# A vision tower on one core: bias rows cut to one partition, and five pieces of work moved around the first attention

## The chip, the cores and the metric

The kernel runs on one NeuronCore of a Trainium2 chip. The metric is the device time of one execution in microseconds (us). The core has TensorE (PE, with its weight loads shown as PEld), VectorE (DVE), ScalarE (ACT), GpSimd (POOL) and SyncE (SP), which here issues every DMA. Each engine works through its own list of instructions in order; between engines only semaphores order the work.

## The reference, cut to what matters

Sixteen images of 3 x 96 x 96 are cut into 36 patches each, 576 tokens of width 64. Four layers follow, each an attention part and a feed-forward part, both of the form `h = layernorm(h + part(h))`. What the change touches is the embedding, the first attention, and weights used later:

```python
h = einsum('bnk,ek->bne', patches, W) + b                     # token embedding
x = layernorm(h) * ln_w + ln_b                                # L0 attention
u, v, base = silu(x @ Wu + bu), silu(x @ Wv + bv), silu(x @ Wbase + bbase)
q, k = rope(base * q_w + q_b), rope(base * k_w + k_b)
kernel = square(relu(q @ k.T / 1024 + bias))
h = layernorm(h + u * (kernel @ v) @ Wo + bo)
```

Then come a top-1 mixture of experts, a linear recurrence (LRU) with a top-2 mixture, a max-plus attention with 8 keys kept and a top-2 mixture, and a plain attention with a mixture chosen by the largest gate.

## The kernel before, in words

Everything stays in SBUF. Activations lie as [128, 288]: partitions 0 to 63 are the features of the first 288 tokens, 64 to 127 those of the second 288 (HALF = 288, TOK = 576). PSUM is used by banks: ZA and ZB are pairs of banks for products, G a pair for gates and statistics, YB the accumulator of the residual stream (`psY`), MB for small things. A layer norm is a chain of engines: ScalarE squares psY (L767), TensorE sums by products with `mean` (`variance`, L376), ScalarE takes the root, VectorE the reciprocal (L939), TensorE broadcasts it (L383), VectorE multiplies (L944). The mean needs no work there, as all weights that write to psY have their rows centred beforehand: `centre_rows` (L926 to L931) is one `tensor_reduce` into `row_sums` and one `scalar_tensor_tensor` that subtracts the mean in place, with a wait between them. Its two lines are L929 and L931; the largest centring, of lru_c1 to b2_2 (20 groups of 64 columns on 128 partitions), is written out at L1054 and L1060 instead, with the product u_ctx (L1057) between its halves.

There is no planner: the order on each engine is written by hand.

SyncE (L244 to L268) issues the loads in the order tok weights, six patches, constants, weight groups a0, cen and f0, bconsts (bfloat16 constants), selectors, and the rest.

GpSimd fills constants (L299 to L304, the third fill is `ones`), computes the angle of the LRU, and then waits at L319 in `gates32(0)` (L297), which turns the first gates to float32 as soon as VectorE has them. Behind it come the tables of the LRU (L322 to L342, `lru_tab`), and then two copies, L344 (64 x 2304 bfloat16 into KB) and L347 (56 x 640 into QB), which need bconsts and are needed by the attention of layer 2 (L609).

TensorE has `idle(n, bank)` (L369): n products of 128 x 512 bfloat16 zeros whose results nobody reads. They stand in its list ahead of waits. The start is L474 to L489: six idle products, a wait for `ones` and for the tok weights, two bias products for v (L479, `ones` times `bv_row` spread over 4 x 128 columns), a wait for the centred rows (`rows_c`), the token bias (L482), and 24 instructions for six patches (L487). A float32 product is two MATMUL instructions. In the first attention (L493 to L538) the list is: projections, `idle(8)`, wait for the rotated queries, `idle(4)`, the residual product (L516, by L396) after waits for `silu_u` and `hp`, wait for the keys, query-key products (L520), the bias row bo (L524), `idle(2)`, wait for the kernel matrix, context products (L530), `idle(4)`, wait for u_ctx, and Wo (L536), which ends the accumulation.

VectorE centres tok_w, tok_b, then Wo and bo_row (L1019 to L1023), rotates queries (L1035 to L1038) and keys (L1040 to L1043), forms the kernel matrix (L1046, L1048), does the first half of the large centring (L1054), u_ctx (L1057) and the second half (L1060). ScalarE computes the two SiLUs of base, four scaled copies qp, qs, kp, ks (L812), the SiLUs of v and u, then squares.

In `bv_row`, `tok_b_row` and `bo_row` only partition 0 holds values; the other 127 rows of the packed weights are zero, so a product over 128 rows with a `ones` of 128 rows gives the same as one over row 0.

Of the kernel before, what the change touches and what calls it, by code (L numbers as in the profile page):

```python
# [7 lines left out]
ALU = mybir.AluOpType  # L8
ACT = mybir.ActivationFunctionType
AX = mybir.AxisListType.X  # L10
# [4 lines left out]
P = 128  # L15
IMAGES, SIDE, PATCH, CHANNELS = 16, 96, 16, 3
POS = (SIDE // PATCH) ** 2
TOK = IMAGES * POS
D = 64
HALF = TOK // 2  # L20
# [31 lines left out]
OFF = {}  # L52
# [43 lines left out]
def tower(nc, patches, weights, consts, bconsts, sels, maskk, bias3, scratch, out):  # L96
    with ExitStack() as ctx:
        def sb(name, shape, dt=F32):
            return ctx.enter_context(nc.sbuf_tensor(name, shape, dt))
# [9 lines left out]
        def w(name, rows=P, r0=0):  # L109
            a, b = OFF[name]  # L110
            return WT[r0:r0 + rows, a:b]
# [5 lines left out]
        def cb(name, rows=P, r0=0):  # L117
            a, b = BOFF[name]
            return BT[r0:r0 + rows, a:b]
# [9 lines left out]
        ones = sb("ones", [P, HALF])  # L129
# [155 lines left out]
        def _(pool):  # L285
# [8 lines left out]
            def gates32(n):  # L294

                pool.wait_ge(S["comb_t"], n + 1)
                pool.tensor_copy(CTF[0:6 * E, :], CT3[0:6 * E, :]).then_inc(S["ctf_ready"], 1)  # L297
# [20 lines left out]

            gates32(0)  # L319
# [7 lines left out]
            while known < POS - 1:  # L327
# [15 lines left out]
            pool.wait_ge(S["bconst"], 16)  # L343
            pool.tensor_copy(KB[0:64, :].rearrange("p (s e) -> p s e", s=POS),  # L344
                             cb("id2", 64).unsqueeze(1).to_broadcast([64, POS, D])).then_inc(S["idrep"], 1)
            pool.wait_ge(S["idrep"], 1)
            pool.tensor_copy(QB[64:120, :], cb("selk", 56, 64)).then_inc(S["idrep"], 1)  # L347
            pool.wait_ge(S["idrep"], 2)
# [14 lines left out]
        def _(pe):  # L363
            mm = pe.matmul

            def idle(n, bank):

                for _ in range(n):
                    mm(PS[:, bank, :], idle_in[:, 0:P], idle_in[:, :], start=True, stop=True)  # L369
# [24 lines left out]
            def residual(name, stop=False):  # L394

                mm(psY, c(name), HP[:, :], start=True, stop=stop, skip_group_check=True)  # L396
# [78 lines left out]
            idle(6, ZA)  # L475
            pe.wait_ge(S["filled"], 3)
            pe.wait_ge(S["tok_w"], 16)
            for j in range(2):
                mm(PS[:, ZB + j, :].rearrange("p (a e) -> p a e", a=4), ones[:, 0:P],  # L479
                   w("bv_row").unsqueeze(1).to_broadcast([P, 4, P]), start=True, stop=False, skip_group_check=True)  # L480
            pe.wait_ge(S["rows_c"], 2)
            mm(psY, w("tok_b_row"), ones[:, :], start=True, stop=False, skip_group_check=True)  # L482
# [30 lines left out]
            idle(4, G)  # L513
            pe.wait_ge(S["silu_u"], 1)
            pe.wait_ge(S["hp"], 1)
            residual("ident")  # L516
# [6 lines left out]
            pe.wait_ge(S["wo_c"], 1)  # L523
            mm(psY, w("bo_row"), ones[:, :], start=False, stop=False, skip_group_check=True)  # L524
            idle(2, G)
# [7 lines left out]
            idle(4, MB)  # L533
# [377 lines left out]
        def _(dve):  # L911
            steps = [0]

            def step(ins):
                steps[0] += 1
                ins.then_inc(S["dve_step"], 1)

            def sync():
                dve.wait_ge(S["dve_step"], steps[0])
# [103 lines left out]
            centre_rows(OFF["bo_row"][0], 1, 2, "wo_c")  # L1023

# [6 lines left out]
            def parity(x):  # L1031
# [18 lines left out]
            dve.wait_ge(S["wo_c"], 1)  # L1050
            dve.wait_ge(S["w_cen"], 16)
            cen_at, cen_n = OFF["lru_c1"][0], (OFF["b2_2"][1] - OFF["lru_c1"][0]) // D
            cen = WT[:, cen_at:cen_at + cen_n * D].rearrange("p (g d) -> p g d", d=D)
            step(dve.tensor_reduce(csum[:, 0:cen_n], cen, AX, ALU.add))  # L1054
# [4 lines left out]
            sync()  # L1059
            dve.scalar_tensor_tensor(cen, csum[:, 0:cen_n].unsqueeze(2).to_broadcast([P, cen_n, D]), -1.0 / D, cen,  # L1060
                                     ALU.mult, ALU.add).then_inc(S["cen_c"], 1)
# [406 lines left out]
```

## Time and profile before

| | us |
|---|---|
| median of 3 runs | 185.84 |
| the runs | 185.84, 185.88, 184.32 |
| the profiled execution, its own time | 185.84 |
| its span, first to last instruction | 184.1 |
| busy: PE / PEld / DVE / ACT / POOL | 158.9 / 72.9 / 105.4 / 69.2 / 28.5 |
| mean granted TensorE clock | 0.981 |

The time is that of the whole execution, the span what the profile's instructions cover; 1.7 us lie around it. Busy times of engines overlap. Matmuls are pipelined and their ends are modelled, so a group of them is best read by the starts of the instructions around it. "Idle before" names what ended an engine's idle time.

### The profile page before, as it was taken

Reading aid. Unit: us, or ns where it says so; the run is one execution under the profiler, and the core shown is the slowest. Engines: PE = TensorE matmul, PEld = TensorE weight load, DVE = VectorE, ACT = ScalarE, POOL = GpSimd, SP = SyncE. Lnnn points to the kernel's source line nnn. Section 1 sums busy time; section 2 is a strip of 40 time slices with the busy share of each in tenths; the row PEclk is TensorE's granted clock in tenths of the full one; section 3 lists DMA queues with packets and bytes.
Section 4 is the critical chain, followed back from the end, with each engine's and each line's share of the span. In section 5 each row is a group of like instructions: output and inputs, shape, how many; then the busy total and the mean of one; then the engine's idle time right before and its main releaser. Section 6 shows DMA issues by size and latency. Waiting matters only on the chain.

```text
span 184.1 us, 2928 instructions
## 1 busy us (share of the span) xinstructions
PE 158.9 (86%) x1135; PEld 72.9 (40%) x1135; DVE 105.4 (57%) x324; ACT 69.2 (38%) x117; POOL 28.5 (16%) x79
## 2 busy tenths in 40 slices
PE   6999799899999988889978865699799997999950
PEld 2455366333333444334523121356333354573410
DVE  6224788454567374863756998716647422204884
ACT  3746906645460103634300000435723256563020
POOL 7300000187792000010000000000085000000000
PEclk9999999999999999999999999999999999996996
DMA  6999900000000000000220000000000000000001
GB/s 187 344 431 266 367 35 4 0 2 0 5 2 0 0 0 0 4 0 0 42 60 0 0 0 0 0 4 0 4 0 0 2 4 0 0 4 0 0 0 32
DMA packets 4916, 8.26 MB, mean 45 GB/s; under 512 B 2747, under 2 KB 2875, under 8 KB 4774
## 3 DMA queue, kind: packets, MB, share of 16 engines
q1 hardware_dynamic: 4902, 8.07, 13.5%
q8 instruction: 9, 0.15, 0.3%
q14 instruction: 5, 0.04, 0.1%
HBM read 7.70 MB, written 0.37 MB: 44 GB/s over the span
## 4 chain that ended last, share of the span: by engine, by line
PE 56%; DVE 27%; ACT 7%; DMA 5%; issue 3%; POOL 0%; DVEq 0%; ACTq 0%; POOLq 0%
PE ps L427 8%; PE ps L369 8%; PE ps L414 7%; DVE scores L1177 5%; PE ps L421 4%; PE ps L751 3%; PE ps L383 3%; PE ps L376 3%; DVE scores_rest L1188 2%; DMA k_scratch<-k_parts_tok 2%; DMA weights_sb<-weights 2%; PE ps L479 2%; PE ps L487 2%; DMA k_parts_img<-k_scratch 2%; DVE hidden_gated L998 2%
## 5 line engine op out<-in xcount | busy, mean ns | idle before, releaser
L369 PE MATMUL ps<-idle_operand 128*128 128x512 bf16 x170 | 46.1, 389 | 7.5 <-DVE scores_rest L1188 1.8
L998 DVE TENSOR_TENSOR hidden_gated<-hidden,ps 128x288 f32<-128x288 f32 x56 | 22.2, 450 | 14.6 <-PE ps L421 14.6
L787 ACT ACTIVATE hidden<-ps,weights_sb 128x576 f32<-128x576 f32 x28 | 20.2, 737 | 17.8 <-PE ps L414 15.4
L369 PEld LDWEIGHTS ps<-idle_operand 128*128 128x128 bf16 x170 | 14.5, 102 | 26.7 <-issue 5.3
L779 ACT ACT_TABLE_LOAD x16 | 20.5, 1283 | 0.3
L427 PE MATMUL ps<-hidden_gated,weights_sb 128*64 128x288 f32 x112 | 19.8, 432 | 0.9 <-DVE hidden_gated L998 0.8
L297 POOL CAST combine_parts_T<-combine_parts_T 48x288 f32<-48x288 bf16 x3 | 1.3, 418 | 105.6 <-DVE combine_parts_T L970 105.6
L767 ACT ACTIVATE squares<-ps 128x288 f32<-128x288 f32 x8 | 3.3, 410 | 33.6 <-PE ps L427 10.3
L414 PE MATMUL ps<-h,weights_sb 64*128 64x288 f32 x80 | 14.5, 449 | 1.0 <-ACT hidden L787 0.8
L936 DVE COPY centred<-ps 128x288 f32<-128x288 f32 x8 | 3.7, 456 | 18.0 <-ACT squares L767 18.0
L1177 DVE TENSOR_REDUCE scores<-ps 128x32 f32<-128x512 f32 (+1 forms) x15 | 8.8, 663 | 3.6 <-PE ps L621 3.6
L751 PE MATMUL ps<-weights_sb,hidden 128*128 128x512 f32 (+1 forms) x20 | 10.6, 689 | 0.0
L421 PE MATMUL ps<-combine_parts_T,selectors 128*128 128x288 bf16 x40 | 9.1, 292 | 0.8 <-DVE combine_parts_T L970 0.8
L414 PEld LDWEIGHTS ps<-h,weights_sb 64*128 64x128 f32 x80 | 6.3, 185 | 8.7 <-ACT hidden L787 4.7
L853 ACT ACTIVATE scores<-scores 128x800 f32<-128x800 f32 x1 | 0.9, 869 | 22.6 <-DVE scores L1199 22.6
L427 PEld LDWEIGHTS ps<-hidden_gated,weights_sb 128*64 128x64 f32 x112 | 5.5, 134 | 9.1 <-DVE hidden_gated L998 5.7
L414 PE MATMUL ps<-xn,weights_sb 64*128 64x288 f32 x32 | 5.6, 448 | 1.3 <-ACT hidden L787 1.3
L421 PEld LDWEIGHTS ps<-combine_parts_T,selectors 128*128 128x128 bf16 x40 | 3.0, 96 | 9.1 <-DVE hidden_gated L998 5.5
L751 PEld LDWEIGHTS ps<-weights_sb,hidden 128*128 128x128 f32 (+1 forms) x20 | 3.8, 199 | 6.3 <-issue 6.3
L376 PEld LDWEIGHTS ps<-consts_sb,squares 128*96 128x96 f32 x48 | 4.7, 164 | 3.9 <-ACT squares L767 3.9
L383 PE MATMUL ps<-consts_sb,rstd 96*64 96x96 f32 x108 | 6.2, 253 | 0.0
L619 PE MATMUL ps<-bconsts_sb,q_parts 128*128 128x512 bf16 (+1 forms) x15 | 5.7, 377 | 0.6 <-DMA k_parts_img<-k_scratch 0.6
(270 smaller groups left out, 225.4 us busy)
## 6 DMA issues: line engine op xcount, KB each, us to landing
patch_sb<-patches SPq DMA_DIRECT2D x6, 288.0 KB, 5.4
weights_sb<-weights SPq DMA_DIRECT2D x1, 1108.0 KB, 9.5
weights_sb<-weights SPq DMA_DIRECT2D x1, 717.0 KB, 15.5
weights_sb<-weights SPq DMA_DIRECT2D x1, 689.0 KB, 14.2
weights_sb<-weights SPq DMA_DIRECT2D x1, 640.0 KB, 7.3
weights_sb<-weights SPq DMA_DIRECT2D x1, 512.0 KB, 11.9
weights_sb<-weights SPq DMA_DIRECT2D x1, 394.0 KB, 12.9
weights_sb<-weights SPq DMA_DIRECT2D x1, 375.5 KB, 6.5
```

Source lines behind the costliest of these rows:

```text
L369: mm(PS[:, bank, :], idle_in[:, 0:P], idle_in[:, :], start=True, stop=True)
L376: last = mm(psVar[:, 2 * t:2 * t + 2], SQ[:, cols(t)], c("mean"), start=True, stop=True)
L383: last = mm(dst[rows(h), cols(t)], RS[:, at + 2 * t + h:at + 2 * t + h + 1].to_broadcast([TT, D]), c("ident", TT)[:, 0:TT], start=True, st ...
L414: last = mm(PS[:, z + h, 0:HALF], w1[rows(h), ch, :], src[rows(h), :], start=True, stop=True)
L421: mm(PS[:, G + h, 0:HALF], sel[:, g, h, :], CT3[:, :], start=True, stop=True)\
L427: last = mm(PS[rows(h), YB, 0:HALF], w2[:, ch, :], HG[:, ch % GRING, h, :], start=False, stop=(ch == chunks - 1), skip_group_check=True)
L619: mm(PS[:, n % 4, 0:keys * D].rearrange("p (s e) -> p s e", e=D), QA[:, j * P:(j + 1) * P], cb("id2").unsqueeze(1).to_broadcast([P, keys, ...
L751: last = mm(y3(q), tok3(q, ch), wd[:, ch, :], start=False, stop=(ch == 1), skip_group_check=True)
L779: act.activation(warm[:, tables[0]:tables[0] + 1], warm[:, 0:1], func)
L787: act.activation(HR[:, at % RING, :, :], two(ZA if ch % 2 == 0 else ZB), func, bias=w(f"b1_{n}")[:, ch:ch + 1]).then_inc(S["act_out"], 1)
L998: dve.tensor_tensor(HG[:, at % GRING, h, :], HR[:, at % RING, h, :], PS[:, G + h, 0:HALF], ALU.mult)\
L1177: dve.tensor_reduce(SC[:, j, :, 8 * g:8 * g + keys].rearrange("p h s -> p s h"), PS[:, n % 4, 0:keys * D].rearrange("p (s h d) -> p s h d" ...
```

## The change

The `ones` tile shrinks to one partition, and the three bias products read one partition of both operands. TensorE's first six idle products go; two are put behind the v bias. On GpSimd the two copies move ahead of `gates32(0)`. On VectorE the large centring is done as one `centre_rows` call ahead of the rope. On TensorE the residual product moves from before the query-key products, and the bo row from behind them, to behind the context products; the numbers of idle products around them change from 4, 2, 4 to 6, 4, 3.

```diff
--- before.py
+++ after.py
@@ -126,7 +126,7 @@
         WRG, BRC = sb("router2_gamma", [P, 2 * E]), sb("router2_bias", [TT, E])
         RS = sb("rstd", [TT, 4 * NT])
         eps = sb("eps", [P, 2])
-        ones = sb("ones", [P, HALF])
+        ones = sb("ones", [1, HALF])
         csum = sb("row_sums", [P, 32])
 
         U, B1, B2 = (sb(n, [P, TOK]) for n in ("u_sb", "base_sb", "base_sw_sb"))
@@ -316,6 +316,12 @@
             link(pool.memset(sk[:, 0:1], 0.0))
             link(pool.memset(rr[:, 0:TOK:POS], 0.0))
 
+            pool.wait_ge(S["bconst"], 16)
+            pool.tensor_copy(KB[0:64, :].rearrange("p (s e) -> p s e", s=POS),
+                             cb("id2", 64).unsqueeze(1).to_broadcast([64, POS, D])).then_inc(S["idrep"], 1)
+            pool.wait_ge(S["idrep"], 1)
+            pool.tensor_copy(QB[64:120, :], cb("selk", 56, 64)).then_inc(S["idrep"], 1)
+            pool.wait_ge(S["idrep"], 2)
             gates32(0)
 
             pool.wait_ge(S["lru_sin"], 2)
@@ -340,12 +346,6 @@
             pool.tensor_scalar(Sin[:, :], sk[:, :], par[:, 3:4], c("sign"), ALU.mult, ALU.mult).then_inc(S["lru_tab"], 1)
             pool.tensor_scalar(Cout[:, :], ck[:, :], c("sign"), None, ALU.mult).then_inc(S["lru_tab"], 1)
             pool.tensor_scalar(Sout[:, :], sk[:, :], -1.0, None, ALU.mult).then_inc(S["lru_tab"], 1)
-            pool.wait_ge(S["bconst"], 16)
-            pool.tensor_copy(KB[0:64, :].rearrange("p (s e) -> p s e", s=POS),
-                             cb("id2", 64).unsqueeze(1).to_broadcast([64, POS, D])).then_inc(S["idrep"], 1)
-            pool.wait_ge(S["idrep"], 1)
-            pool.tensor_copy(QB[64:120, :], cb("selk", 56, 64)).then_inc(S["idrep"], 1)
-            pool.wait_ge(S["idrep"], 2)
             gates32(1)
             pool.wait_ge(S["w_r2"], 16)
             pool.tensor_scalar(WRG[:, :], w("Wr"), w("gam2"), None, ALU.mult).then_inc(S["wr_gam"], 1)
@@ -472,14 +472,14 @@
 
 
             pe.wait_ge(S["still"], 1)
-            idle(6, ZA)
             pe.wait_ge(S["filled"], 3)
             pe.wait_ge(S["tok_w"], 16)
             for j in range(2):
-                mm(PS[:, ZB + j, :].rearrange("p (a e) -> p a e", a=4), ones[:, 0:P],
-                   w("bv_row").unsqueeze(1).to_broadcast([P, 4, P]), start=True, stop=False, skip_group_check=True)
+                mm(PS[:, ZB + j, :].rearrange("p (a e) -> p a e", a=4), ones[0:1, 0:P],
+                   w("bv_row", 1).unsqueeze(1).to_broadcast([1, 4, P]), start=True, stop=False, skip_group_check=True)
+            idle(2, ZA)
             pe.wait_ge(S["rows_c"], 2)
-            mm(psY, w("tok_b_row"), ones[:, :], start=True, stop=False, skip_group_check=True)
+            mm(psY, w("tok_b_row", 1), ones[0:1, :], start=True, stop=False, skip_group_check=True)
             tokw = w("tok_w").rearrange("p (k d) -> p k d", k=IN_K)
             for k in range(IN_K):
                 pe.wait_ge(S[f"patch{k}"], 16)
@@ -510,19 +510,14 @@
             pe.wait_ge(S["silu_base"], 2)
             idle(8, G)
             pe.wait_ge(S["q_ready"], 1)
-            idle(4, G)
-            pe.wait_ge(S["silu_u"], 1)
-            pe.wait_ge(S["hp"], 1)
-            residual("ident")
+            idle(6, G)
             pe.wait_ge(S["k_ready"], 1)
             for b in range(IMAGES):
                 r0, q = img(b)
                 last = mm(PS[r0:r0 + POS, ZA, q * POS:(q + 1) * POS], KF[:, b * POS:(b + 1) * POS],
                           QF[:, b * POS:(b + 1) * POS], start=True, stop=True)
             last.then_inc(S["qk_done"], 1)
-            pe.wait_ge(S["wo_c"], 1)
-            mm(psY, w("bo_row"), ones[:, :], start=False, stop=False, skip_group_check=True)
-            idle(2, G)
+            idle(4, G)
             pe.wait_ge(S["kern_ready"], 1)
             pe.wait_ge(S["silu_v"], 1)
             for b in range(IMAGES):
@@ -530,7 +525,12 @@
                 last = mm(PS[:, ZB + b % 2, q * POS:(q + 1) * POS], V[r0:r0 + POS, q, :],
                           KT[r0:r0 + POS, q, :], start=True, stop=True)
             last.then_inc(S["ctx_done"], 1)
-            idle(4, MB)
+            pe.wait_ge(S["silu_u"], 1)
+            pe.wait_ge(S["wo_c"], 1)
+            pe.wait_ge(S["hp"], 1)
+            residual("ident")
+            mm(psY, w("bo_row", 1), ones[0:1, :], start=False, stop=False, skip_group_check=True)
+            idle(3, MB)
             pe.wait_ge(S["uc_ready"], 1)
             for h in range(2):
                 last = mm(PS[rows(h), YB, 0:HALF], w("Wo"), UC[:, h * HALF:(h + 1) * HALF],
@@ -1021,6 +1021,10 @@
             steps[0] += 1
             sync()
             centre_rows(OFF["bo_row"][0], 1, 2, "wo_c")
+            dve.wait_ge(S["wo_c"], 1)
+            dve.wait_ge(S["w_cen"], 16)
+            centre_rows(OFF["lru_c1"][0], P, (OFF["b2_2"][1] - OFF["lru_c1"][0]) // D, "cen_c")
+
 
             tab_c = c("rope_c").unsqueeze(1).to_broadcast([P, IMAGES, POS])
             tab_s = c("rope_s").unsqueeze(1).to_broadcast([P, IMAGES, POS])
@@ -1047,18 +1051,10 @@
                                           w("bias_rel").unsqueeze(1).to_broadcast([P, 8, POS]), ALU.mult, ALU.add))
             dve.scalar_tensor_tensor(KT[:, :, :], ST[:, :, :], 0.0, ST[:, :, :], ALU.max, ALU.mult)\
                .then_inc(S["kern_ready"], 1)
-            dve.wait_ge(S["wo_c"], 1)
-            dve.wait_ge(S["w_cen"], 16)
-            cen_at, cen_n = OFF["lru_c1"][0], (OFF["b2_2"][1] - OFF["lru_c1"][0]) // D
-            cen = WT[:, cen_at:cen_at + cen_n * D].rearrange("p (g d) -> p g d", d=D)
-            step(dve.tensor_reduce(csum[:, 0:cen_n], cen, AX, ALU.add))
             dve.wait_ge(S["silu_u"], 1)
             dve.wait_ge(S["ctx_done"], 1)
             dve.tensor_tensor(parity(UC), parity(U), PS[:, ZB:ZB + 2, 0:8 * POS].rearrange("p a (q n) -> p a q n", q=8),
                               ALU.mult).then_inc(S["uc_ready"], 1)
-            sync()
-            dve.scalar_tensor_tensor(cen, csum[:, 0:cen_n].unsqueeze(2).to_broadcast([P, cen_n, D]), -1.0 / D, cen,
-                                     ALU.mult, ALU.add).then_inc(S["cen_c"], 1)
 
 
             def router(n, scaled):
```

## Rows read from the trace of the kernel before

**Rows 1.** The page: the chain that ended last, by engine.
```profile
PE 56%; DVE 27%; ACT 7%; DMA 5%; issue 3%; POOL 0%; DVEq 0%; ACTq 0%; POOLq 0%
```

**Rows 2.** The chain that ended last, in order of time: start us, us, what.
```profile
4.21 3.10 PE ps L479 x4
...
7.79 3.06 PE ps L487 x24
...
26.90 0.66 PE ps L536 x4
```

**Rows 3.** Timelines of TensorE's products and of its weight loads, 1 to 8 us.
```profile
1.18 2.74 PE L369 MATMUL ps<-idle_operand 128*128 128x512 bf16 x6 [1.18 <-DVE idle_operand L1001]
...
6.04 0.34 PEld L479 LDWEIGHTS ps<-weights_sb,ones 128*128 128x128 f32 x1 [0.52 <-issue]
6.71 0.19 PEld L482 LDWEIGHTS ps<-ones,weights_sb 128*128 128x128 f32 x1 [0.33 <-issue]
7.14 0.19 PEld L482 LDWEIGHTS ps<-ones,weights_sb 128*128 128x128 f32 x1 [0.24 <-issue]
```

**Rows 4.** Windows late in the span: PE, PEld, DVE, ACT, POOL busy, clock, DMA.
```profile
166.50:167.00 0.50, 0.50 (x2) 0.19 (x2) 0.41 (x3) 0.00 (x0) 0.00 (x0) 0.94 0.00 0
170.00:170.50 0.50, 0.50 (x2) 0.45 (x2) 0.30 (x1) 0.00 (x0) 0.00 (x0) 0.65 0.00 0
181.00:182.00 1.00, 0.00 (x0) 0.00 (x0) 0.70 (x3) 0.11 (x1) 0.00 (x0) 0.50 0.15 33
```

**Rows 5.** L700's products; then DMA: patches' landing, issues (KB, us), SyncE's timeline.
```profile
155.84 1.12 PE L700 MATMUL ps<-probs_T,h_by_image 36*64 36x36 f32 x32 [0.24 <-ACT probs_T L884]
...
DMA to landing us min/median/max: 3.6/5.4/6.0
...
weights_sb<-weights SPq DMA_DIRECT2D x1, 640.0 KB, 7.3
...
bconsts_sb<-bconsts SPq DMA_DIRECT2D x1, 256.0 KB, 10.5
...
6.59 0.54 SPq L251 DMA_DIRECT2D bconsts_sb<-bconsts  x1
```

**Rows 6.** VectorE's timeline: the first rope instruction, the large centring's second.
```profile
17.63 0.76 DVE L1035 TENSOR_TENSOR qp<-qp,consts_sb 128x576 f32<-128x576 f32 x1 [2.31 <-ACT qp L812]
...
26.72 1.48 DVE L1060 SCALAR_TENSOR_TENSOR weights_sb<-row_sums,weights_sb 128x1280 f32<-128x1280 f32 x1
```

**Rows 7.** GpSimd: copies (timeline), L325 (groups); VectorE's L998 (ns, min/median/max).
```profile
53.49 2.10 POOL L344 COPY k_parts_img<-bconsts_sb 64x2304 bf16<-64x2304 bf16 x1
55.65 0.72 POOL L347 COPY q_part_sel<-bconsts_sb 56x640 bf16<-56x640 bf16 x1
...
L325 POOL TENSOR_SCALAR lru_cos<-lru_t 128x1 f32<-128x1 f32 x1 | 0.2, 232 | 0.1
...
L998 DVE TENSOR_TENSOR hidden_gated<-hidden,ps x56: 445/448/456, 36.4 to 144.1; 128x288 f32<-128x288 f32 x56
```

**Rows 8.** Timelines of VectorE and GpSimd around 5 us.
```profile
4.68 0.56 DVE L931 SCALAR_TENSOR_TENSOR weights_sb<-row_sums,weights_sb 128x384 f32<-128x384 f32 x1
...
5.58 0.28 DVE L931 SCALAR_TENSOR_TENSOR weights_sb<-row_sums,weights_sb 1x128 f32<-1x128 f32 x1
...
5.03 0.30 POOL L307 TENSOR_SCALAR lru_par<-lru_par 128x1 f32<-128x1 f32 x1 [1.27 <-ACT lru_par L795]
5.40 0.18 POOL L308 CAST lru_turns<-lru_par 128x1 int32<-128x1 f32 x1
5.64 0.26 POOL L309 CAST lru_par<-lru_turns 128x1 f32<-128x1 int32 x1
```

**Rows 9.** TensorE's timeline, 22 to 27 us.
```profile
22.83 0.75 PE L524 MATMUL ps<-ones,weights_sb 128*128 128x288 f32 x2
23.42 0.59 PE L369 MATMUL ps<-idle_operand 128*128 128x512 bf16 x2
...
25.86 1.04 PE L369 MATMUL ps<-idle_operand 128*128 128x512 bf16 x4
```

## The prediction

> **What bounds the kernel now.** I read the page first, then the chain of waits in order of time, then each engine's timeline over the stretch that the diff touches, from the start to 28.2 us. TensorE is 56% of the chain that ended last and VectorE 27% [rows 1]: the tower is one dependent line of small products, and an engine's idle time matters only where the chain passes. Everything that the diff moves lies in two pieces of that chain [rows 2]. The first is TensorE alone: the bias rows from 4.21 us, the token bias, then the 24 patch products until 10.85. The second is the attention of layer 0: ScalarE's two SiLUs, VectorE's rope, the query-key products, the context products, four idle products and the Wo product at 26.90. Further down the edits touch only work with slack: the moved centring is first needed at L565, in the second layer.
>
> **Part 1, the start.** The change removes the six idle products of L475, puts two behind the bias rows and cuts the operands of the three bias products from 128 rows to one. The weights arrive at about 4.1 us, and before that the engine now does nothing. The six idle products were not on the path, but they had a by-product. They take 2.74 us [rows 3], with the last one's 0.6 taken off 0.43 each, which is 512 columns at 1.2 GHz (0.427), the lower of the two levels, though the clock column of the windows reads 1.00 there. The float32 loads at 6.71 and 7.14 are 0.43 apart, which is 2.4 GHz (a float32 instruction passes its 512 columns twice; at the lower level that is 0.85), and the two before them 0.67, between the levels. So the clock rose at about 6.5 us, 5.3 us after the first product at 1.18. That is the state in which the chain's work begins; without the early work the rise comes no earlier and probably later.
> At the high level the chain's piece holds 4 x 0.43 = 1.7 us (bias rows), 0.5 (token bias, between 7.31 and 7.79) and 3.06 (patches), 5.3 together, and the new idle pair adds 2 x 0.21 = 0.43. The trace ends at 10.85; half of the 2.3 us before the rise is lost, so 4.2 + 5.3 + 1.15 = 10.65, 0.2 short of the row. With the rise at T the new end is 4.2 + 5.7 + 0.2 + (T - 4.2)/2 = 8.0 + T/2. Bounds: T = 6.5 as now gives 11.25 (+0.4); T = 7.6, 3.4 us after the first product as in the late stage, where the clock column falls 0.06 before 167 and is back at about 170.35 (0.65 of that half microsecond's mean), TensorE busy all through [rows 4], gives 11.8 (+1.0); T = 9.5, again 5.3 us after the first, gives 12.75 (+1.9). I take +1.4, between the last two. The duration of the bias products I leave as it is: no product with one row is in the trace, but those with 36 rows and 36 columns take 1.12 / 32 = 0.035 us each [rows 5], and 36 columns passed twice at 2.4 GHz are 0.030, so time went by columns. The patches are no second limit: all are issued by 4.0 us, and the slowest lands 6.0 after its issue [rows 5].
>
> **Part 2, VectorE.** The centring of lru_c1 to b2_2 (20 groups of 64) moves from around the context products to ahead of the rope. Its two instructions take 1.48 each; the second stands in [rows 6]. Where they stood they cost almost nothing: the sum ran beside the context products, and the subtraction beside Wo, up to 28.2, about when the next copy of psY can start. Where they go there is a gap of 2.31 us, from 15.32 to 17.63, while VectorE waits for ScalarE's qp; 0.04 + 1.48 + 0.04 + 1.48 + 0.04 = 3.08 fills it and runs 0.77 over. The rope behind it is six instructions of 0.76 without a gap, so all 0.77 is on the path. Its weights are in place: 640 KB, landing 7.3 us after an issue before 6.6 [rows 5].
>
> **Part 3, GpSimd.** The two copies, 2.10 and 0.72 us [rows 7], leave the place behind the LRU tables, where they cost nothing, and run as soon as bconsts has landed: 6.59 + 10.5 = 17.1 us [rows 5]. GpSimd is idle from 7.3 until the first gates exist at 36, so gates32(0), queued behind them, isn't late. But at 17.1 VectorE is in the centring and the rope, whose instructions (all but the sum) read two tensors from SBUF. In the old place it ran only hidden_gated products with one operand in PSUM, and those kept 445 to 456 ns throughout [rows 7]. Does the trace show the two engines at once, each with SBUF reads and VectorE with two operands? Twice, in short ones [rows 7, 8]: VectorE's subtraction at 4.68 ends at 5.24, and GpSimd's L307 from 5.03 ends at 5.33, 0.297 long where L325, also one column with constants, takes 0.232; the subtraction at 5.58 ends at 5.86, and L309 from 5.64 ends at 5.90, 0.262 long while its neighbour L308, also a cast of one column, takes 0.18 from 5.40. Both ended just behind VectorE's end and 0.07 late. Bounds: nothing, if that is chance, up to the whole of both copies, 2.82, if the engines take turns and VectorE is the one that waits.
> With turns, and part 1 at +1.4: VectorE is free at 16.73, sums to 18.25 (one operand, no hindrance), GpSimd holds the turn 17.1 to 19.2, the subtraction runs 19.2 to 20.7, the second copy 20.7 to 21.4, and the rope begins at 21.4 instead of 17.63: +3.77, with part 1 and the 0.77 inside it. Without turns: 1.4 + 0.77 = +2.2. I take the turns, as the two rows nearest to the case point there.
> The Trainium skill has a rule on just this (SBUF — State Buffer, section Who interferes with whom): a VectorE instruction with two SBUF inputs contends with a GpSimd instruction that reads SBUF, and the one that comes second waits for the whole of the other. By that rule the sum is the 190.4 below, by the 0.07 us of the two rows taken as all there is it is 188.8.
>
> **Part 4, TensorE in the attention.** Before the keys, six idle products (1.3 us) stand for four and the residual; the queries are ready 2.1 us ahead of the keys (rope instructions 3 and 6), so both end in time: nothing. Behind the query-key products, four idle products stand for the bo row and two: 4 x 0.22 against 0.59 + 2 x 0.22, both shorter than the two instructions in which VectorE makes the kernel matrix: nothing. Behind the context products stood four idle products, 25.86 to Wo's 26.90 [rows 2, 9], just as long as VectorE's u_ctx needs. There now stand the residual, the bo row and three idle products: 0.59 (22.83 to 23.42 in the rows) twice, and 3 x 0.22 + 0.1 = 0.77, 1.95 in all if the change of kind costs as in the row, 1.6 if only the columns count (0.48 x 2 + 0.65). Against 1.0 that is +0.6 to +0.95 on the path; I take +0.8. The waits added there (silu_u, wo_c, hp) are long met.
>
> **Sum.** 3.77 + 0.8 = 4.6 us. The profiled execution took 185.84 with a span of 184.1 and is the median itself, so 190.4. Later stages shift as a whole.
>
> **Rivals.**
> *The engines don't get in each other's way.* 1.4 + 0.77 + 0.8 = 3.0: 188.8. With part 1 at its low end and part 4 at 0.6 it is 1.8, 187.6. For it: the 0.07 us may be a matter of the operation. 30%.
> *The low clock lasts.* If products with one row don't raise the clock, the count begins with the idle pair at 7.6 (bias rows wholly at the low level, 4 x 0.85) and T is 12.9: the patches end at 14.45, +3.6. The copies are then over (17.1 to 20.0) before the subtraction at 20.5, and the rope begins at 22.0: 4.4 + 0.8 = 5.2, 191.0. Or the clock falls in the attention: with the forecast's times TensorE is idle from 20.5 to 23.7 for q_ready, and the clock column reads 0.50 by 181, after 3.6 us without a product [rows 4]. One low stretch of 3.4 us there adds up to 1.7, 192.1. 13%.
> *One-row products are short* (not slower). Its place is L479, 3.1 us long now. If time went by rows too, and each took 0.11 (a quarter of 0.43), the bias rows would end at 4.7; the token bias waits for the centred row until 5.9, the patches could start at 6.1 instead of 7.79, and the bo row costs 0.1 instead of 0.6. With the rise at 6.5, part 1 becomes -1.3 (patches landing by 9.5), and with part 2 at 0.77 and part 4 at 0.3 the sum is -0.2: 185.6. It decides from a bias product under 0.3 us. Against it: the 36-row products. The Trainium skill says the same (TensorE: Matmul & The Clock Gate, section Why this matters for your kernels): a single product of 32 rows takes the time of one of 128; by it this rival has no gain. 8%.
> *The last stage keeps its clock.* The low stretch at 167 costs half of its 3.4 us, 1.7 [rows 4]; shifted work may meet it elsewhere. Without clashes that is 188.8 - 1.7 = 187.1. 4%.
>
> **Numbers.** The forecast has 45%; the predicted time is its 190.4. The range is 186.8 to 192.0: down to the second case less about a microsecond for the spread of the runs shown (184.32 to 185.88), up to a low stretch of clock in the attention. About 1% is what a measurement of this kernel can tell from no change. Slower by over 1% (above 187.7): the forecast, the long low clock and nearly all of the case without clashes, 0.82. Within 1%: its low end and the last two cases but for their lowest part, 0.13. Faster: 0.05.
>
> **What would show it.** Right: the first L479 loads 0.85 apart and the patches ending at 11.3 to 12.8; the subtraction L931 of 1280 elements well over 1.48 us, or starting late, while GpSimd's copy runs at 17 to 19; the first rope instruction at about 21.4; 1.6 to 1.95 us from the last context product to Wo. Wrong: rope instructions starting at 19.8 with the copies beside them at 2.10 and 0.72 (then 188.8), copies stretched instead of VectorE's work, bias products shorter than 0.4 us, or Wo starting within 1.0 of the context products.

## The result and the profile after

The kernel after takes 193.06 us in the median (191.43 to 195.23, 4 runs) against 185.49 before; the ratio of the timed runs is 1.0344 with the interval 1.0295 to 1.0393, so 6.4 us. It is slower, as forecast. By the ratio the time is 185.49 x 1.0344 = 191.9, just inside the range, whose upper end is 192.0; the plain median lies 1.1 above that end. The profiled execution took 191.28 with a span of 189.5, 5.4 more than before. The median holds two runs in a disturbed, slower state (193.54 and 195.23), and the ratio leaves such runs out, which also makes it smaller than the medians suggest for two kernels below, a_idle6 and b_rows64.

The page's chain by engine, after:

```profile
PE 54%; DVE 32%; DMA 5%; ACT 4%; issue 3%; POOL 0%; DVEq 0%; ACTq 0%; POOLq 0%
```

ScalarE's share fell by 3 points and TensorE's by 2, and VectorE's rose by 5 [rows 1]: it is now VectorE, not ScalarE, that carries the chain ahead of the rope. The chain of waits in order of time (start us, us, what):

```profile
3.99 3.75 PE ps L478 x4
7.74 0.96 PE ps L369 x2
8.70 1.25 PE ps L482 x2
9.96 5.54 PE ps L487 x24
...
18.53 1.00 DVE xn L1018
...
20.87 1.50 DVE row_sums L929
22.37 0.02 issue
22.39 1.49 DVE weights_sb L931
...
27.38 0.77 DVE k_rot L1047
...
31.98 0.68 PE ps L396 x2
32.66 0.68 PE ps L532 x2
33.34 0.75 PE ps L369 x3
34.10 0.64 PE ps L536 x4
```

The 24 patch instructions take 5.54 us where they took 3.06 [rows 2]. Why, the weight loads say (timeline of the loads):

```profile
4.98 0.33 PEld L478 LDWEIGHTS ps<-weights_sb,ones 1*128 1x128 f32 x1 [0.52 <-issue]
...
5.83 0.33 PEld L478 LDWEIGHTS ps<-weights_sb,ones 1*128 1x128 f32 x1 [0.52 <-issue]
...
13.30 0.24 PEld L487 LDWEIGHTS ps<-patch_sb,weights_sb 128*64 128x64 f32 x2 [0.24 <-issue]
13.78 0.24 PEld L487 LDWEIGHTS ps<-patch_sb,weights_sb 128*64 128x64 f32 x2 [0.24 <-issue]
14.26 0.24 PEld L487 LDWEIGHTS ps<-patch_sb,weights_sb 128*64 128x64 f32 x2 [0.24 <-issue]
```

The bias loads are 0.85 apart, and each pair of patch loads, whose two products run side by side, still comes 0.48 after the one before (288 columns, twice, at 1.2 GHz). TensorE is at the lower level until nearly the end of the patches, at about 14.9; before, it rose at 6.5 [rows 3]. VectorE and GpSimd in the same stretch:

```profile
17.26 2.10 POOL L320 COPY k_parts_img<-bconsts_sb 64x2304 bf16<-64x2304 bf16 x1 [10.17 <-DMA bconsts_sb<-bconsts]
...
18.53 1.00 DVE L1018 TENSOR_SCALAR xn<-q_rot,weights_sb 128x288 f32<-128x288 f32 x1
19.42 0.72 POOL L323 COPY q_part_sel<-bconsts_sb 56x640 bf16<-56x640 bf16 x1
...
19.68 0.53 DVE L931 SCALAR_TENSOR_TENSOR weights_sb<-row_sums,weights_sb 128x64 f32<-128x64 f32 x1
...
23.80 0.75 DVE L1039 TENSOR_TENSOR qp<-qp,consts_sb 128x576 f32<-128x576 f32 x1
```

L1018 took 0.43 before and is now held until the first copy is over; the small subtraction, 0.23 before, ends when the second copy does. The large centring and the rope run undisturbed, as the copies are past. The rope begins at 23.80 instead of 17.63 [rows 6].

The shift of the same instructions between the two profiles: end of the patches 10.78 to 15.42, +4.6; projections 14.46 to 19.58, +5.1; last rope instruction 21.32 to 27.38, +6.1; Wo 26.86 to 34.03, +7.2; first hidden product of layer 0 (L414) 30.83 to 37.96, +7.1. It then stays at +7.1 for 136 us, up to the last stage, and 1.7 come back there:

```profile
173.75 8.99 PE L751 MATMUL ps<-weights_sb,hidden 128*64 128x512 f32 x20
```

Before (timeline of the kernel before):

```profile
166.65 10.64 PE L751 MATMUL ps<-weights_sb,hidden 128*64 128x512 f32 x20
```

The difference is the clock's low stretch at 167 [rows 4]. Now the stretch falls at 114, among idle products (windows; the clock is the column after POOL's):

```profile
114.00:117.00 3.00, 3.00 (x8) 1.07 (x9) 2.96 (x31) 0.00 (x0) 0.00 (x0) 0.50 0.00 0
```

There VectorE picks the eight largest scores and nobody waits for TensorE, so it costs nothing. 7.1 - 1.7 = 5.4 is the whole difference of the spans. Nothing ties those 1.7 us to the change: these 20 products take 8.99 us in eleven of the fourteen profiles here, seven of them of edits to the kernel before, and 10.6 to 10.7 in three, of which the profile before happens to be one.

### The profile page after: what moved, and what is told of

It reads as the page before. It is cut to its first block, busy times and chain, and to the rows that moved or that the text cites. A ratio compares the mean times of both kernels' runs of the same rounds, so it can differ in the third digit from the quotient of the medians.

```text
span 189.5 us, 2926 instructions
## 1 busy us (share of the span) xinstructions
PE 161.5 (85%) x1134; PEld 73.7 (39%) x1134; DVE 106.3 (56%) x324; ACT 69.2 (37%) x117; POOL 28.6 (15%) x79
## 4 chain that ended last, share of the span: by engine, by line
PE 54%; DVE 32%; DMA 5%; ACT 4%; issue 3%; POOL 0%; DVEq 0%; ACTq 0%; POOLq 0%
PE ps L427 8%; PE ps L369 7%; PE ps L414 7%; DVE scores L1173 5%; PE ps L421 3%; PE ps L487 3%; PE ps L383 3%; PE ps L376 3%; PE ps L751 2%; PE ps L478 2%; DVE hidden_gated L998 2%; DVE scores_rest L1184 2%; DMA k_scratch<-k_parts_tok 2%; DMA weights_sb<-weights 2%; DMA k_parts_img<-k_scratch 2%
## 5 line engine op out<-in xcount | busy, mean ns | idle before, releaser
L998 DVE TENSOR_TENSOR hidden_gated<-hidden,ps 128x288 f32<-128x288 f32 x56 | 22.2, 450 | 14.5 <-PE ps L421 14.4
L414 PE MATMUL ps<-h,weights_sb 64*128 64x288 f32 x80 | 14.4, 449 | 1.1 <-ACT hidden L787 0.8
L414 PEld LDWEIGHTS ps<-h,weights_sb 64*128 64x128 f32 x80 | 6.3, 185 | 8.7 <-ACT hidden L787 4.7
L751 PE MATMUL ps<-weights_sb,hidden 128*128 128x512 f32 (+1 forms) x20 | 9.0, 600 | 0.0
L478 PE MATMUL ps<-weights_sb,ones 1*128 1x512 f32 x4 | 3.7, 1088 | 4.0 <-DMA weights_sb<-weights 4.0
L414 PE MATMUL ps<-xn,weights_sb 64*128 64x288 f32 x32 | 5.6, 448 | 1.3 <-ACT hidden L787 1.3
```

The lines of the kernel that those rows point to most:

```text
L414: last = mm(PS[:, z + h, 0:HALF], w1[rows(h), ch, :], src[rows(h), :], start=True, stop=True)
L751: last = mm(y3(q), tok3(q, ch), wd[:, ch, :], start=False, stop=(ch == 1), skip_group_check=True)
L998: dve.tensor_tensor(HG[:, at % GRING, h, :], HR[:, at % RING, h, :], PS[:, G + h, 0:HALF], ALU.mult)\
```

## The experiments

Names with a_ start from the kernel after, those with b_ from the kernel before. Each was timed beside the kernel before on the same chip.

**Is it the rows?** Four kernels. a_rows128 undoes only the cut to one row:

```diff
-        ones = sb("ones", [1, HALF])
+        ones = sb("ones", [P, HALF])
...
-                mm(PS[:, ZB + j, :].rearrange("p (a e) -> p a e", a=4), ones[0:1, 0:P],
-                   w("bv_row", 1).unsqueeze(1).to_broadcast([1, 4, P]), start=True, stop=False, skip_group_check=True)
+                mm(PS[:, ZB + j, :].rearrange("p (a e) -> p a e", a=4), ones[:, 0:P],
+                   w("bv_row").unsqueeze(1).to_broadcast([P, 4, P]), start=True, stop=False, skip_group_check=True)
```

(and the same for the token bias and bo).

> The kernel after, with the ones tile and the three bias products back at 128 rows; the six early idle products stay away. Theory 1 (products of one row don't raise the clock): the four bias instructions at 4.0 us now count, the clock is up before the patches are half done, and the 24 patch instructions take 3.1 to 4.5 us instead of 5.6; their end comes 2.5 to 4 us earlier than in the kernel after, and the time falls by about that, to 188.0 to 190. Theory 2 (only the early start counts, the rows don't): patches at 5.6 us as now, time within 0.5 us of the kernel after.

Measured: 188.70 us, ratio 1.0234 (1.0162 to 1.0307), 4.3 us above before and about 2 below the kernel after. Its timeline:

```profile
8.84 3.13 PE L487 MATMUL ps<-patch_sb,weights_sb 128*64 128x288 f32 x24
```

The patches end at 11.9, 3.5 us earlier. Theory 1 holds for the profile; the time falls by less than the patches gain, and in the profile the copies now cost 0.8 us more (below).

b_rows1 does the cut alone, on the kernel before, with its six early idle products in place:

```diff
-        ones = sb("ones", [P, HALF])
+        ones = sb("ones", [1, HALF])
...
-                mm(PS[:, ZB + j, :].rearrange("p (a e) -> p a e", a=4), ones[:, 0:P],
+                mm(PS[:, ZB + j, :].rearrange("p (a e) -> p a e", a=4), ones[0:1, 0:P],
```

> The kernel before with only the bias products cut to one row (the six idle products stay). If one-row products don't hold the clock: up on account of the idle products or not at all by 6.5, and at the lower level for 3.4 us or more among bias rows and patches; patches end 1 to 3 us later than in before, time 1 to 3 us above it. If the row count alone didn't matter with early idle products in place: patches in 3.1 us, time within 0.4 of before.

Measured: 189.00 us, ratio 1.0213 (1.0141 to 1.0284), 3.9 us, more than expected and the largest cost of any single edit. The profiled execution, 187.38, is the fastest of the four: its patches end at 13.7, 2.9 us later than in the kernel before, and the rest of the 3.9 is not shown. The timeline of TensorE:

```profile
4.19 3.75 PE L479 MATMUL ps<-weights_sb,ones 1*128 1x512 f32 x4 [0.28 <-DMA weights_sb<-weights]
7.74 1.16 PE L482 MATMUL ps<-ones,weights_sb 1*128 1x288 f32 x2
8.83 4.92 PE L487 MATMUL ps<-patch_sb,weights_sb 128*64 128x288 f32 x24
```

a_idle6 puts the early products back and keeps one row:

```diff
+            idle(6, ZA)
```

> The kernel after, with the six idle products back at the start; the bias products keep one row. Theory 1 (rows): the clock still isn't up when the bias rows run, or falls back among them, since their 3.75 us at the low level count for nothing; patches mostly at the low level, a gain under 1.5 us. Theory 2 (early start): the clock rises at about 6.5 us as in the kernel before, the patches take 3.1 us and end near 11.3, a gain of 3.5 to 4.5 us.

Measured: 191.31 us (188.27 to 195.95), ratio 1.0273 (1.0131 to 1.0415), 1.3 us below the kernel after by the ratios but too wide to size the gain. The windows of its profile show what happens:

```profile
5.00:8.00 3.00, 3.00 (x12) 1.00 (x12) 0.76 (x3) 2.17 (x4) 1.72 (x9) 1.00 1.03 370
8.00:11.40 3.40, 3.40 (x18) 1.74 (x16) 0.00 (x0) 0.73 (x2) 0.00 (x0) 0.50 1.04 418
```

The clock is up early among the bias rows (their last loads, at 4.88 and 5.31, are 0.43 apart), and at 8.0 it falls, behind 3.8 us of products almost without a pause, 2.9 of them products of one row. So an engine that the trace shows busy throughout can lose its clock. That the rows are the reason is shown by the pairs of kernels that differ in them alone (a_rows128 and the kernel after, b_rows1 and the kernel before); this one profile fits it. The gain of under 1.5 us that I expected was wrong for this execution, the fastest of the four (its patches end 3.2 us earlier), since the fall came late.

b_rows64 asks where the loss begins:

```diff
-        ones = sb("ones", [P, HALF])
+        ones = sb("ones", [64, HALF])
```

> The kernel before with the bias products at 64 rows instead of 128 (of which one holds values either way). It asks where between one row and 128 the loss begins. If any product of more than a few rows holds the clock up: the patches take 3.1 to 3.5 us and the time is within 0.4 us of before. If what counts grows with the rows, 64 may not do: the clock comes up later than in before, or falls among the patches as with one row, and the time is 1 to 4 us above before.

Measured: three runs at 184.15 to 185.03, three at 187.48 to 189.11, ratio 0.9998 (0.9954 to 1.0043) from the first three alone. It doesn't show that 64 rows are free. In the profile, of one of the first group, the bias rows run at the upper level from the start and the patches then wait for their DMAs. Why the other three were 3 to 4 us longer isn't shown, and the question stays open.

**What are the early products worth?** b_no_early takes only them away:

```diff
-            idle(6, ZA)
...
+            idle(2, ZA)
```

> The kernel before without its six early idle products and with two behind the v bias; rows stay 128. By the prediction's formula, end of the patches = 8.0 + T/2 with T the rise of the clock: T 7.5 to 10, patches ending 11.8 to 13.0, time 1.0 to 1.9 us above before. If the early products had been worth nothing: only the 0.4 us of the new pair.

Measured: 186.42 us, ratio 1.0083 (1.0039 to 1.0127), 1.5 us. Its timeline:

```profile
8.16 3.13 PE L487 MATMUL ps<-patch_sb,weights_sb 128*64 128x288 f32 x24
```

The patches end at 11.22; the spacing of the products puts the rise at 6.8, and 8.0 + 6.8 / 2 is 11.4. The formula holds in three more profiles: T = 8.0 and 11.9 in a_rows128, 9.5 and 12.6 (12.75 by the formula) in a_rows128_pool_back, 14.9 and 15.4 in the kernel after.

One pair of profiles is not enough to price the start, for the rise moves from execution to execution of the same instructions. This one shows only 0.4 us more than the kernel before (11.22 against 10.78). But the kernel before has a late rise, at 6.5: with the same start, b_centre's bias loads are 0.43 apart from 4.64 on and its patches end at 9.92. Over the profiles with 128 rows, the patches end at 10.78, 10.42, 10.60, 9.92 and 9.94 with the early products (before, b_pool_moved, b_pe_order, b_centre, b_centre_pe) and at 11.22, 11.89 and 12.62 without. The means are 1.6 apart, which agrees with the timed 1.5.

**Do VectorE and GpSimd take turns?** b_pool_moved moves only the two copies, on the kernel before:

```diff
+            pool.tensor_copy(KB[0:64, :].rearrange("p (s e) -> p s e", s=POS),
+                             cb("id2", 64).unsqueeze(1).to_broadcast([64, POS, D])).then_inc(S["idrep"], 1)
...
             gates32(0)
```

> The kernel before, with only GpSimd's two copies moved ahead of its first wait for gates. They then start at 17.1 us, where VectorE's rope runs. Theory 1 (turns): the first copy starts at 17.1 ahead of the first rope instruction, which then ends only after 19.2 (2.3 instead of 0.76 us, or starts late), the second copy costs another 0.5 to 0.8; the keys are ready 2.2 to 2.6 us late and the time is 2.0 to 2.6 us above the kernel before. Rival (no turns for instructions with two inputs): rope at 0.76 each, time within 0.3 us of before.

Measured: 187.19 us, ratio 1.0141 (1.0012 to 1.0270), 2.6 us. VectorE's timeline:

```profile
17.28 2.42 DVE L1035 TENSOR_TENSOR qp<-qp,consts_sb 128x576 f32<-128x576 f32 x1 [2.31 <-ACT qp L812]
19.62 1.27 DVE L1037 TENSOR_TENSOR qs<-qs,consts_sb 128x576 f32<-128x576 f32 x1
20.93 0.76 DVE L1038 TENSOR_TENSOR q_rot<-qp,qs 128x576 f32<-128x576 f32 x1
```

The first copy, 16.98 to 19.08, holds back the first rope instruction, which ends 0.6 us behind it; the second is itself held (1.13 instead of 0.72) and then holds L1037. The keys come 2.1 us later, counted from the projections. On top of this TensorE waits 2.87 us for the queries and its clock falls (window):

```profile
22.90:26.10 3.20, 2.92 (x36) 1.70 (x35) 1.85 (x5) 0.00 (x0) 0.00 (x0) 0.50 0.05 22
```

which takes another 1.0 us up to Wo. The wait alone doesn't decide this: TensorE waited just as long at the same place in a_rows128 and kept the clock, as its idle products behind the wait show.

```profile
23.35 1.47 PE L369 MATMUL ps<-idle_operand 128*128 128x512 bf16 x6 [3.00 <-DVE q_rot L1042]
```

a_rows128 also shows the turns where the prediction had put them, for its start is close to the one forecast (VectorE, then GpSimd):

```profile
16.47 1.49 DVE L929 TENSOR_REDUCE row_sums<-weights_sb 128x20 f32<-128x1280 f32 x1
17.99 2.65 DVE L931 SCALAR_TENSOR_TENSOR weights_sb<-row_sums,weights_sb 128x1280 f32<-128x1280 f32 x1
20.56 1.27 DVE L1039 TENSOR_TENSOR qp<-qp,consts_sb 128x576 f32<-128x576 f32 x1
```

```profile
17.19 2.10 POOL L320 COPY k_parts_img<-bconsts_sb 64x2304 bf16<-64x2304 bf16 x1 [10.01 <-DMA bconsts_sb<-bconsts]
19.35 1.87 POOL L323 COPY q_part_sel<-bconsts_sb 56x640 bf16<-56x640 bf16 x1
```

The sum, with one operand, isn't touched beside the running copy; the subtraction ends 1.2 us late; the second copy waits for it and then delays the rope by 0.5. In the kernel after, an instruction with one SBUF tensor (L1018) was held too. The Trainium skill (SBUF — State Buffer, section Who interferes with whom) has these cases: single-input VectorE instructions that can enter a 2-port mode contend as well, tensor_reduce doesn't, and who starts first decides. The traces agree, with 1.00 against 0.43 us, 1.49 against 1.48, and the copy of 0.72 held to 1.87.

a_pool_back undoes only this edit in the kernel after (the diff is the reverse of that above).

> The kernel after, with GpSimd's two copies back behind the LRU tables. Theory 1 (the engines take turns on SBUF reads): the instruction L1018 (one SBUF input, 288 columns float32) falls from 1.00 to 0.43 us and the subtraction of 64 columns from 0.53 to 0.23; the attention's chain comes 0.6 to 0.9 us earlier, time 0.6 to 0.9 us lower. Rival (L1018 was long for another reason, such as the DMA traffic or its scalar operands): it stays at 1.0 and the time is unchanged within 0.3.

Measured: 189.83 us, ratio 1.0294 (1.0220 to 1.0369), 0.9 us below the kernel after by the ratios. Their intervals overlap, so it is the trace that carries the figure. VectorE:

```profile
17.82 0.43 DVE L1018 TENSOR_SCALAR xn<-q_rot,weights_sb 128x288 f32<-128x288 f32 x1
18.16 0.21 DVE L929 TENSOR_REDUCE row_sums<-weights_sb 128x1 f32<-128x64 f32 x1
18.41 0.22 DVE L931 SCALAR_TENSOR_TENSOR weights_sb<-row_sums,weights_sb 128x64 f32<-128x64 f32 x1
```

From the end of the patches to the last rope instruction it is 11.09 us here, 11.96 in the kernel after. So the copies cost 0.9 in the kernel after, and about twice as much where the chain runs earlier: counted the same way, 1.7 in a_rows128 and 2.1 in b_pool_moved.

**The attention's two edits.** b_centre moves only the centring:

```diff
+            dve.wait_ge(S["wo_c"], 1)
+            dve.wait_ge(S["w_cen"], 16)
+            centre_rows(OFF["lru_c1"][0], P, (OFF["b2_2"][1] - OFF["lru_c1"][0]) // D, "cen_c")
...
-            step(dve.tensor_reduce(csum[:, 0:cen_n], cen, AX, ALU.add))
...
-            dve.scalar_tensor_tensor(cen, csum[:, 0:cen_n].unsqueeze(2).to_broadcast([P, cen_n, D]), -1.0 / D, cen,
-                                     ALU.mult, ALU.add).then_inc(S["cen_c"], 1)
```

> The kernel before with only VectorE's large centring moved ahead of the rope. Theory: 3.0 us of centring in a gap of 2.3 us; the rope starts 0.7 to 0.8 us late, its instructions stay at 0.75, and the time is 0.6 to 0.8 us above before. Rival (the second half in its old place had cost something too, so the two cancel): within 0.3 us of before.

Measured: 184.22 us, ratio 0.9970 (0.9925 to 1.0016). In the profile Wo comes 0.5 us later, counted from the projections (13.60 to 26.54, before 14.46 to 26.86). b_pe_order changes only TensorE's order:

```diff
-            idle(4, G)
-            pe.wait_ge(S["silu_u"], 1)
-            pe.wait_ge(S["hp"], 1)
-            residual("ident")
+            idle(6, G)
...
-            idle(4, MB)
+            pe.wait_ge(S["silu_u"], 1)
+            pe.wait_ge(S["wo_c"], 1)
+            pe.wait_ge(S["hp"], 1)
+            residual("ident")
+            mm(psY, w("bo_row"), ones[:, :], start=False, stop=False, skip_group_check=True)
+            idle(3, MB)
```

> The kernel before with only TensorE's order in the first attention changed as in the change (residual and bo row behind the context products, idle products 6, 4, 3). Theory (the list of products between the context products and Wo is the limit): from the first of them to Wo 1.9 to 2.1 us instead of 1.0 (in the kernel after it is 31.91 to 34.03, 2.1), so the time is 0.9 to 1.1 us above the kernel before. Rival (it hides behind VectorE's u_ctx, or the query-key products start earlier without the residual): within 0.3 us of before.

Measured: 184.49 us, ratio 1.0003 (0.9963 to 1.0042). Its timeline:

```profile
23.77 1.98 PE L525 MATMUL ps<-kernel_T,v_sb 36*128 36x36 f32 x32
25.67 0.75 PE L396 MATMUL ps<-h,consts_sb 128*128 128x288 f32 x2
26.26 0.65 PE L532 MATMUL ps<-ones,weights_sb 128*128 128x288 f32 x2
26.75 0.81 PE L369 MATMUL ps<-idle_operand 128*128 128x512 bf16 x3
27.49 0.71 PE L536 MATMUL ps<-u_ctx,weights_sb 128*64 128x288 f32 x4
```

From the first context product to Wo 3.72 us, before 2.91: 0.8 more. Neither edit shows in its timed runs, whose intervals reach 0.7 to 0.8 us to each side; b_centre's ends at +0.3 us, so the 0.5 of its profile alone would be no proof. So both went into one kernel, b_centre_pe (the two diffs together), with more rounds.

> The kernel before with both edits of the attention together: the large centring ahead of the rope and TensorE's new order. Alone, the profiles gave the one 0.5 us and the other 0.8 us up to Wo, and neither showed in the timed runs. If they are real and nothing gives them back: Wo 1.3 us later than in before, measured from the projections (L498), and the time 1.0 to 1.6 us above before (ratio 1.005 to 1.009). If something further down gives them back: Wo 1.3 late, ratio within 0.003 of 1.

Measured: 185.09 us, ratio 1.0050 (1.0012 to 1.0087), 0.9 us; Wo is 1.4 us later from the projections (13.62 to 27.38). The two edits together are a real cost, at the low end of what was expected; how it splits is known only from the profiles.

**Do the parts add up?** a_rows128_pool_back keeps the missing early products, the centring and the order (its diff is that of a_rows128 with that of a_pool_back).

> The kernel after with 128-row bias products and GpSimd's copies in their old place: what is left are the early idle products, the centring and TensorE's order. If the parts add up: the later start of the clock 1.0 to 1.3, centring 0.7, order 1.0, so 2.7 to 3.0 us above the kernel before and 1.5 to 2.0 below the kernel after with 128 rows alone. If the clash of the engines was hidden in part behind ScalarE's copies: less than 1.2 us below it.

Measured: 187.68 us, ratio 1.0155 (1.0088 to 1.0223), 2.9 us. Its parts alone were 1.5 and 0.9. From there the copies add 1.4 (a_rows128, 4.3) and the single row 2.1 (the kernel after, 6.4). The single edits on the kernel before sum to 1.5 + 3.9 + 2.6 + 0.9 = 8.9, more than 6.4. Two overlaps fit the direction, though no run tests them as the reason for the size: missing early products and one-row products delay the same rise of the clock, and once the chain is late the copies meet cheaper work.

**A better version.** Between the weights and the patches the kernel before runs 1.7 us of v bias (more at the low clock) on the chain, though nobody needs it before L503. b_split_bv leaves one of the two products there, where it covers the wait for the centred rows, and puts the other in place of three idle products:

```diff
-            for j in range(2):
+            def bv(j):
...
+            bv(0)
...
             pe.wait_ge(S["w_a0"], 16)
-            idle(3, ZA)
+            bv(1)
```

> The kernel before with the second of the two v bias products taken out of the start, where the chain passes, and put in place of the three idle products ahead of the wait for xn. If the start is limited by TensorE: the token bias starts at about 6.0 (rows_c) instead of 7.1, the patches end 0.6 to 1.1 us earlier, the later place costs at most 0.2, time 0.4 to 0.9 us below before. Rivals: the landing of the patches becomes the limit (gain under 0.3 us); or, since patches now run before the clock is up, the gain of the start is halved.

Measured: 183.80 us, ratio 0.9946 (0.9910 to 0.9982), 1.0 us faster than the kernel before. Its timeline:

```profile
3.88 2.05 PE L479 MATMUL ps<-weights_sb,ones 128*128 128x512 f32 x2
5.72 1.20 PE L484 MATMUL ps<-ones,weights_sb 128*128 128x288 f32 x2
6.84 3.21 PE L489 MATMUL ps<-patch_sb,weights_sb 128*64 128x288 f32 x24
```

The patches end at 10.0 instead of 10.8 though here the clock came up only at about 7. The 1.0 us rests on the timed runs; the profiles above show that the end of the patches also moves by 0.9 by itself.

## Why the prediction was right and where not

**Right: the sign, and where the loss arises.** The missing early products, the copies, the centring and the order each cost something, the first and the last about what was priced, the copies and the centring less; all of the loss is there by Wo (+7.2 us), and the shift is the same at 173 us (+7.1).

**The step that failed: part 1.** It let the clock rise at T = 7.6 to 9.5 us on the assumption that the bias products count for the clock as they do for time. They took their time by columns, as argued (0.85 us each at the low level), but the clock stayed at the low level behind them: T was 14.9, and part 1 cost 4.6 instead of 1.4. With 128 rows in the same order (b_no_early, a_rows128, a_rows128_pool_back) T was 6.8, 8.0 and 9.5 and part 1 0.4, 1.1 and 1.8, so the step was sized about rightly for the rows that it had assumed. The formula in T was right; its input wasn't. The sentence that the rise "comes no earlier" without the early work took one execution's 6.5 for the kernel's: b_centre's clock, up by 4.6, shows that it moves. The missing early products were worth 1.5 us, the one row 2.1 on top.
The failed input was written down as the first half of the rival "The low clock lasts", at 13% with another case. That rival said T = 12.9, +3.6, and copies that are over before the large subtraction; measured were 14.9, +4.6, and copies over before the large subtraction, as it said. With T = 14.9 the rival's sum would have been 192 or so.

**Part 3, the turns:** the mechanism is shown by three kernels, and the place forecast (subtraction, then rope) is that of a_rows128, whose 4.3 us are close to the forecast's 4.6. In the kernel after it took another place. The chain was so late that the copies met L1018 and the subtraction of 64 columns, and cost 0.9 instead of the 1.6 that part 3 adds to 1.4 + 0.77. That L1018 with its single SBUF tensor could be held was not foreseen. By the same count of the profiles, the copies cost 1.7 in a_rows128, as priced. The two short rows on which the turns were based [rows 8] pointed the right way.

**Part 2, the centring:** 0.77 forecast, 0.5 in the profile of b_centre, as the centring took 2.93 us instead of 3.08 and the rope's second instruction no longer waits for ScalarE's qs. **Part 4, the order:** 0.8 forecast, 0.8 in b_pe_order; 1.1 in the kernel after, where the residual product needs 0.68 us to the next kind instead of 0.59 and the bo product, now of one row, 0.68 instead of 0.49. The two together measured 0.9.

**The last stage** was held to shift as a whole. It shifted by 7.1 and shrank by 1.7, since the clock's low stretch fell elsewhere; this was priced (1.7) but only beside the case without clashes. Without it the profiled execution would have taken 193.

**Luck in the total.** The sum came out at 4.6 us and the spans differ by 5.4, but by terms that cancel: part 1 was 3.2 too small, parts 2 and 3 together 1.0 too large (1.4 measured from the end of the patches to the last rope instruction, 2.4 forecast), part 4 0.3 too small, and the last stage gave back 1.7 that the sum doesn't hold. That the ratio's 191.9 lies inside the range is partly luck.

**The rival "One-row products are short"** fell: no instruction of the v bias was shorter than 0.43 us. The Trainium skill (TensorE: Matmul & The Clock Gate, section Why this matters for your kernels) states that a single product of 32 rows takes the time of one of 128. The traces agree down to one row: 0.85 us at the low level with 1 row and with 128. **"The engines don't get in each other's way"** fell with b_pool_moved.

## What to carry to other kernels

Here, cutting a product to the row that holds values saved no time on TensorE and cost the clock: where zeros in the other rows are free, keep the 128. Idle products ahead of the first data can be worth their place even when nothing waits for them, here 1.5 us. Before moving a GpSimd operation into an idle gap of GpSimd, look at what VectorE does in that gap: the copies' place beside the expert products, whose second operand is in PSUM, was free, and beside VectorE instructions that read SBUF alone the same 2.8 us of copies held the chain up by 0.9 to 2.1. Where the rise of the clock moves by itself, compare the timed runs or several profiles, not one pair. A range should take in what happens if the input of a formula falls outside the interval tried, when a rival already names how.

## What the runs showed of the hardware

TensorE's clock doesn't follow the trace's busy time: with bias products of one row it fell at 8.0 us in a_idle6 after nearly gapless products, and came up only at 14.9 in the kernel after, 10.9 us after the first product, and at about 13.4 in a_pool_back, whose start is the same; with 128 rows it came up 2.9 (b_no_early), 3.9 and 5.4 us after the first (a_rows128, a_rows128_pool_back). The clock column reads 1.00 before its first rise, while the spacing of the loads shows the lower level, so the mean granted clock leaves the start out. And the same program's low stretches move from run to run: one in the last stage costs 1.7 us, one among the idle products of layer 2 nothing, and the first rise moves the end of the patches by 0.9 us (9.92 to 10.78 over five profiles with the same start). These two may be most of the spread of 183.3 to 186.4 us that the kernel before shows in 23 runs on one chip; that is argued from the profiles, not tested.
